# Query and key parts stored once in opposite orders, and the first loads of two attention stages spread over projection and attention

**Profiler page.** The page is one execution under the profiler, slowest core; times in us unless marked ns, Lnnn a source line. Parts: engine busy times, 40 slices in busy tenths (PEclk is TensorE's granted clock), DMA queues, the critical chain, the costliest instruction groups (busy, mean ns, idle before and its releaser), DMA issues. The chain is left out here.

```text
span 3277.1 us, 69838 instructions
## 1 busy us (share of the span) xinstructions
PE 2552.4 (78%) x20225; PEld 1822.6 (56%) x20225; DVE 2129.2 (65%) x4755; ACT 1623.2 (50%) x3623; POOL 770.0 (23%) x1097
## 2 busy tenths in 40 slices
PE   3657859999998677999449999997767999983281
PEld 2334533459887333999237777766444666652260
DVE  5967875237788522777756666647877888854266
ACT  1546513332264333776535666651554777762153
POOL 0001100000000365555432222200341222213660
PEclk7989979999999787999779999998888999996696
DMA  3094100111181011222494565600095665610123
GB/s 103 0 225 134 39 13 24 34 42 51 46 153 58 29 47 47 69 70 66 171 240 55 68 71 71 71 2 1 1 273 65 72 71 71 71 45 22 57 85 109
DMA packets 316151, 241.10 MB, mean 74 GB/s; under 512 B 27068, under 2 KB 297836, under 8 KB 315692
## 3 DMA queue, kind: packets, MB, share of 16 engines
q1 hardware_dynamic: 288248, 202.91, 31.3%
q0 software_dynamic: 19072, 28.28, 3.0%
q10 hardware_dynamic: 8704, 8.39, 0.9%
HBM read 139.83 MB, written 96.51 MB: 72 GB/s over the span
## 5 line engine op out<-in xcount | busy, mean ns | idle before, releaser
L2619 ACT ACTIVATE h_pt<-h_ps 128x384 f32<-128x384 f32 (+1 forms) x1024 | 543.5, 545 | 278.1 <-PE h_ps L2528 143.5
L2365 DVE TENSOR_REDUCE h_nm<-h_ps 128x4 f32<-128x1024 f32 (+1 forms) x448 | 539.4, 1220 | 153.5 <-PE h_ps L2499 62.2
L1900 POOL DMA_INDIRECT results<-e_y,e_ykey x208 | 221.2, 1064 | 177.2 <-DVE e_y L1889 158.0
L2547 PE MATMUL h_ps_o<-h_pt,h_vp 128*32 128x256 f32 (+1 forms) x4096 | 246.8, 358 | 1.3 <-ACT h_pt L2619 1.3
L1857 DVE TENSOR_SCALAR e_wt<-w 128x1156 f32 (+1 forms) x208 | 140.0, 674 | 165.3 <-PEq L1626 87.8
L1947 ACT ACTIVATE e_hid<-e_ps_h,e_wt 128x128 f32<-128x128 f32 x688 | 203.4, 369 | 24.5 <-PE e_ps_h L1921 16.2
L1921 PE MATMUL e_ps_h<-e_hT,e_wt 128*128 128x128 f32 x1376 | 195.0, 281 | 15.6 <-ACT e_hT L1942 7.9
L1929 PE MATMUL e_ps_o<-e_wt,e_hid 128*128 128x128 f32 x1376 | 193.4, 278 | 9.5 <-issue 4.9
L2533 PE MATMUL h_ps<-h_sq,h_sk 128*128 128x256 bf16 x1024 | 193.4, 275 | 9.2 <-ACT h_pt L2619 4.4
L1704 POOL DMA_INDIRECT sorted_rows<-e_row,e_pos x128 | 124.6, 974 | 275.1 <-DVE e_row L1682 214.4
L2470 PE MATMUL h_ps<-h_sk,h_sq 128*128 128x256 bf16 x1024 | 154.8, 274 | 43.5 <-DVE h_identb L2347 36.3
(11 more groups left out here) (457 smaller groups left out, 6257.9 us busy)
## 6 DMA issues: line engine op xcount, KB each, us to landing
h_sk<-k_stack SPq DMA_DIRECT2D x192, 128.0 KB
q_stack<-p_parts SPq DMA_DIRECT2D x64, 256.0 KB, 3.2
h_sq<-q_stack SPq DMA_DIRECT2D x64, 256.0 KB
sorted_rows<-pad SPq DMA_DIRECT2D x26, 520.0 KB, 10.2
e_xt<-sorted_rows SPq DMA_DIRECT2D x104, 130.0 KB
e_got<-results SPq DMA_DIRECT2D x24, 512.0 KB, 4.6
k_stack<-p_parts SPq DMA_DIRECT2D x32, 384.0 KB, 3.0
b_tz<-ktab SPq DMA_DIRECT2D x32, 256.0 KB, 7.2
```

Source lines behind the costliest of these rows:

```text
L1900: gp.indirect_dma_start(ys[:, :], bass.IndirectOffsetOnAxis(ap=key[m // 4][:, m % 4:m % 4 + 1], axis=0), y[m][:, :], None).then_inc(return ...
L2365: dve.tensor_reduce(to, got, AX, ALU.max, negate=True).then_inc(s["mx"].sem, 1)
L2547: ins = pe.matmul(ps_o[32 * j:32 * (j + 1), q0:], vp[u % 2][:, t, head(HG * g + j), :], pt[g % 2][:, j, t * SEQ:(t + 1) * SEQ - q0], start ...
L2619: act.activation(pt[g % 2][:, j, :], ps_2[:, h % 2, 0:SW], ACT.Exp, scale=scale).then_inc(s["ex"].sem, 1)
```

**Timings so far.**

| | us |
|---|---|
| median of three runs | 3284.22 |
| profiled execution, its own time | 3279.96 |
| its span | 3277.1 |
| PE busy | 2552.4 (78%) |
| DVE busy | 2129.2 (65%) |
| ACT busy | 1623.2 (50%) |
| POOL busy | 770.0 (23%) |

**Computes.**

```python
# third layer: x is (32, 256, 128)
Q = ((x @ W_dq) @ W_uq).reshape(Bx, Sx, 16, 8)
c_kv = x @ W_dkv
K, V = (c_kv @ W_uk), (c_kv @ W_uv)        # each reshaped as Q
scores = jnp.einsum('bqhd,bkhd->bhqk', Q, K) / math.sqrt(8)
scores = jnp.where(causal, scores, -jnp.inf)
attn = jax.nn.softmax(scores, axis=-1)
out = jnp.einsum('bhqk,bkhd->bqhd', attn, V).reshape(Bx, Sx, 128) @ W_o
# last layer: the same without the mask, q, k, v from x @ wi.T + bi
```

**Change tried.** The query's parts are kept as high, middle, low and the key's as low, middle, high, and both are stored once, in one transfer each. The six row groups of a block are then runs of three, two and one parts, so that a block takes six transfers in place of five (with the clearing of the maxima's rows, seven in place of six). In the projection, the first block is loaded after unit 5's stores and the second after the last store; the attention's own queue loads the values of four blocks, then the third block, and the fourth once the first maxima have moved. The fills of the value buffers move from VectorE to GpSimd, TensorE's wait for VectorE's remaining preparations moves one step later, and ten products that nobody reads are put behind the projection's last ones.

```diff
-HEAD_LOADS = 6
-HI, MID, LOW = 1, (0, 2), (2, 0)
+HEAD_LOADS = 7
+HI, MID, LOW = (0, 2), (1, 1), (2, 0)
...
-            for d, n in ((q_stack, 5), (k_stack, 3)))
+            for d, n in ((q_stack, 3), (k_stack, 3)))
...
                         staggered(pe, NU, S, (2, project), (1, turn), (2, project_v))
+                        dense_products(pe, ps_t, 10, P + SEQ)
...
-                            for a in range(2):
-                                sp.dma_start(q_to[:, 2 * a:2 * a + 2, :], parts[j][:, 0, a:a + 1, :].to_broadcast([P, 2, U])
-                                             ).then_inc(s["stored"][j].sem, 16)
-                            sp.dma_start(q_to[:, 4, :], parts[j][:, 0, 2, :]).then_inc(s["stored"][j].sem, 16)
+                            sp.dma_start(q_to, parts[j][:, 0, :, :]).then_inc(s["stored"][j].sem, 16)
...
-                        staggered(sp, NU, S, (0, store))
-                        for j in range(SLOTS * SEQ // U):
-                            sp.wait_ge(*s["stored"][j].now(0, PARTS))
-                            sp.wait_ge(*s["v_stored"][j].now(0, 16))
-                        for u in range(SLOTS):
+
+                        def load_first(u):
+                            sp.wait_ge(*s["stored"][0].now(0, PARTS))
                             load(sp, u, u, first_in[tag.replace("p", "h")][u])
                             clear_maxima(sp, u, first_in[tag.replace("p", "h")][u])
+
+                        for n in range(NU):
+                            store(n, n % S, n // S)
+                            if n == NU // 3:
+                                load_first(0)
+                        load_first(1)
...
-                    k_set = n_chain[0] + 8
+                    k_set = n_chain[0] + 2
...
                         for b in range(SLOTS):
                             load_values(b, b, first_v[tag])
+                        for b in range(2, SLOTS):
+                            if b == 3:
+                                sp.wait_ge(maxima_in[tag], 48)
+                            load(sp, b, b, first_in[tag][b])
+                            clear_maxima(sp, b, first_in[tag][b])
                         run(sp, step)
...
                     def _(dve):
-                        for n in range(2):
-                            link(dve, dve.memset(vp[n][:, :, :, :], 0.0))
-                            for half in range(2):
-                                link(dve, dve.memset(vp[n][:, :, half:NH:2, 16 * half + HD:16 * half + HD + 1], 1.0))
...
                     def _(gp):
+                        for n in range(2):
+                            gp.memset(vp[n][:, :, :, :], 0.0).then_inc(vp_set[tag], 1)
+                            gp.wait_ge(vp_set[tag], 3 * n + 1)
+                            for half in range(2):
+                                gp.memset(vp[n][:, :, half:NH:2, 16 * half + HD:16 * half + HD + 1], 1.0).then_inc(vp_set[tag], 1)
+                        gp.wait_ge(vp_set[tag], 6)
                         gp.wait_ge(chained, k_set)
...
                     def _(pe):
-                        pe.wait_ge(chained, k_set)
                         pe.wait_ge(ones_in, 16 * SLOTS)
...
-                                if b == 2:
-                                    pe.wait_ge(first_in[tag][3], 16 * HEAD_LOADS)
...
                         def step(b, u, r, first, turn, body, tail):
+                            if isinstance(b, int) and b == -1:
+                                pe.wait_ge(chained, k_set)
...
+                            if isinstance(b, int) and b == 0:
+                                pe.wait_ge(first_in[tag][3], 16 * HEAD_LOADS)
...
-            two = 2 * HD
-            sp.dma_start(heads_in["sq"][u][0:2 * two, :, :], q_rows[0:2 * two]).then_inc(up, 16)
-            for n, part in ((0, 1), (1, 1), (2, 0)):
-                sp.dma_start(heads_in["sk"][u][n * two:(n + 1) * two, :, :], k_rows[part * HD:part * HD + two]).then_inc(up, 16)
-            sp.dma_start(heads_in["sq"][u][2 * two:KR, :, :], q_rows[3 * HD:5 * HD]).then_inc(up, 16)
+            for first, n in ((0, 3), (3, 2), (5, 1)):
+                rows = slice(first * HD, (first + n) * HD)
+                sp.dma_start(heads_in["sq"][u][rows, :, :], q_rows[0:n * HD]).then_inc(up, 16)
+                sp.dma_start(heads_in["sk"][u][rows, :, :], k_rows[(3 - n) * HD:3 * HD]).then_inc(up, 16)
```

More of the change, by code:

```diff
@@ L214, in build @@
         maxima_in = {t: sem(f"{t}_maxima_in") for t in ("h2", "h3")}
+        vp_set = {t: sem(f"{t}_vp_set") for t in ("h2", "h3")}
         first_v = {t: sem(f"{t}_first_v") for t in ("h2", "h3")}
@@ L315, in build @@
                                                ("mid", 2), ("lo", 1), ("lo_gp", last), ("v", 1), ("vc", 1))},
-            stored=[SlotSignal(pool, f"{t}_stored{j}", 64, j, 3) for j in range(3)],
+            stored=[SlotSignal(pool, f"{t}_stored{j}", 32, j, 3) for j in range(3)],
             v_stored=[SlotSignal(pool, f"{t}_v_stored{j}", 16, j, 3) for j in range(3)])) for t, last in (("p2", 2), ("p3", 1))}
@@ L2111, in project @@
                 S = 3
-                PARTS = 4 * 16
+                PARTS = 2 * 16
                 nrm = [sb(f"{tag}_nrm{j}", [P, UT, P], stack=st) for j in range(S)]
@@ L2133, in split @@
                                 if w["b"] is None:
-                                    dve.tensor_tensor(rest[j][:, m, :], ps_qk[j][:, m, :], parts[j][:, m, HI, :],
+                                    dve.tensor_tensor(rest[j][:, m, :], ps_qk[j][:, m, :], parts[j][:, m, HI[m], :],
                                                       ALU.subtract).then_inc(s["r1"].sem, 1)
@@ L2137, in split @@
                                     dve.scalar_tensor_tensor(rest[j][:, m, :], ps_qk[j][:, m, :], w["b"][m],
-                                                             parts[j][:, m, HI, :], ALU.add, ALU.subtract
+                                                             parts[j][:, m, HI[m], :], ALU.add, ALU.subtract
                                                              ).then_inc(s["r1"].sem, 1)
@@ L2212, in first_part @@
                                 if w["b"] is None:
-                                    ins = act.activation(parts[j][:, m, HI, :], ps_qk[j][:, m, :], ACT.Copy)
+                                    ins = act.activation(parts[j][:, m, HI[m], :], ps_qk[j][:, m, :], ACT.Copy)
                                 else:
-                                    ins = act.activation(parts[j][:, m, HI, :], ps_qk[j][:, m, :], ACT.Identity, bias=w["b"][m])
+                                    ins = act.activation(parts[j][:, m, HI[m], :], ps_qk[j][:, m, :], ACT.Identity, bias=w["b"][m])
                                 ins.then_inc(s["hi"].sem, 1)
```

**After the run.** Run time went up by 1.7%.

The kernel after takes 3336.73 us (median of 9 runs, 3334.16 to 3362.38) against 3285.03 us before (median of 10 runs): a ratio of 1.017, 95% interval 1.0147 to 1.0194. It is slower by 52 us. The profiled execution took 3339.5 us, its span is 3337.6 us.

What follows compares the result with a forecast made beforehand. It took a serial hand-over between projection and attention as the bound: 24.7 and 26 us, together 51 off 3284.2, give 3233; with 1 to 2 us per stage back, 3236 us, range 3224 to 3251.

Steps and rivals of the forecast that it cites:

- The hole between projection and attention: From projection's last store to attention's first product: one block's load there instead of four gains 24.7 us, then 26 us.
- the issue of that load: On SyncE in the hole: issuing one block's load takes 4.74 us, ending at about 1688.8.
- The steady blocks: Attention's 64 blocks: no cost in the forecast sum; later landing of loads was named only as a risk.
- the strongest way to the other side: Attention blocks: six runs instead of five land loads later, 1 us in each of 64, 3297 us; slower: chance 0.04.
- What comes back at the seams: Projection and first attention blocks: early load and two late loads compete for transfers, costing 1 to 2 us per stage.

**Why the prediction was wrong.**

- **Main cause.** The kernel after took 3336.73 us, the one before 3285.03. It is slower because a block's load, cut into runs of 24, 16 and 8 rows issued in that order, takes 10.4 us on the transfer engines in place of 7.9, with the same bytes. A block of the attention hides about 9.2 us of load, by our estimate; beyond that TensorE waits at the block's first maximum product. The 58 blocks behind the first three of each stage take 435.9 + 434.1 us in place of 403.1 + 392.6, 74 us more. With the same transfers, but the 16-row run issued ahead of the 24-row run, the load takes 9.2 us, those blocks 403.5 + 396.7, and the kernel 3251.17 us, beside 3274.82 for the kernel before on the same chip.

- **The hole between projection and attention: right, and a little over-sized.** The forecast gave 24.7 and 26 us of gain for keeping only one block's load between the last store and the first product. From last unit to first maximum the traces show 39.6 to 16.3 and 41.1 to 17.5 us, 23.3 and 23.6 us. Part of the difference is the issue of that load: the forecast took 4.74 us from the old cut, and with one transfer more it lasts from 1698.79 to 1703.83 + 0.72, 5.8 us. With the old format kept and only the loads and fills moved, the kernel took 3247.30 us, ratio 0.988, which lies inside the forecast's range of 3224 to 3251: this half of the change works alone.

- **The steady blocks: the step that failed.** The forecast was 3236 us, and its sum put the new cut of the loads at nothing: it took for granted that a load of the same bytes lands as before. It had the later landing only as the strongest way to the other side, 1 us in each of 64 blocks, 3297 us, and left slower a chance of 0.04. That size was what came, with 32.8 / 29 = 1.1 us a block in the first attention and 41.5 / 29 = 1.4 in the second. The reason it gave, six runs in place of five, was not the one: six even runs of 16 rows cost 0.0 and 0.05 us a block, and the uneven cut in its order costs the rest. The trace of before held the warning: a load busy for 7.9 of 13.9 us, needed at the start of the next block, and going at 200 to 300 GB/s in the opening 32-row transfer and at about 105 in the 16-row ones behind it. The rate was not one figure for all shapes, and the change altered the shapes.

- **What comes back at the seams: mis-sized.** The forecast gave 1 to 2 us per stage. The projections are 5.0 and 4.4 us longer and the first to third block 8.3 and 5.1. The early load holds up the projection's stores: ScalarE waited once for 5.2 us in the first and once for 9.2 us in the second for a part buffer whose store was late, where the kernel before shows no such wait in the first and eight, 5.3 us together, in the second; with the new format alone and no early load these waits are 1.1 us in all. And at the start of the first attention TensorE stood 7.20 us until the first maxima's rows had landed, which were under way beside the third block's load. With three even runs of 16 rows these seams are +1.7, +2.4, +1.1 and +0.3 us, so most of it, too, is the slow load:

```profile
ACT p_parts L2215 <- DMA k_stack<-p_parts: 5.2, 1, 5.2
...
ACT p_parts L2217 <- DMA k_stack<-p_parts: 9.2, 1, 9.2
...
1727.90 0.39 PE L2532 MATMUL h_ps<-h_sq,h_sk 128*128 128x256 bf16 x1 [7.20 <-DMA h_sq<-h_mT]
```

  (The waits of the first projection, those of the second, and one line of TensorE's timeline, all of the kernel after.)

- **What doesn't explain it.** One transfer more per block does not: six runs of 16 rows gave 13.9 and 13.6 us a block, 3246.71 us in all. The packets of the busiest transfer engine do not: a load of two runs of 24 rows for query and key, which puts as many on it as the change (counted by the rule cited below), took 7.2 us. A fixed price per transfer does not: splitting the 16-row runs into 8-row ones, eight transfers, added 0.4 us. The rows of the 16-row run do not: at rows 32 to 47 the load still took 10.4 us.

- **What stays open.** Why 16 rows behind 24 go at some 52 to 93 GB/s, when 16 behind 16 go at about 105 and 24 behind 24 at about 147, isn't settled. In these slices the share of the 16 engines is nine tenths or more in all but one, so they hold packets but finish them slowly: over 23 blocks of the kernel after, the median packet of this stretch (2.3 to 5.0 us behind the load's first) takes 129 ns at 65 GB/s, and with three even runs (2.3 to 7.0 us) 88 ns at 104 GB/s.

The Trainium skill's page "DMA: Bandwidth & Descriptors", section "Why a DMA increments its semaphore by 16 and not by 1", says that a transfer runs on the largest number of engines, at most 16, that divides the slowest dimension of both sides, so 24 rows run on 12 and 8 rows on 8. The traces agree in order: the mean share of the engines is 1.26 in 3 us of even 16-row runs, 0.76 in 3 us of 24-row runs and 0.64 in 3.8 us of 8-row runs behind 24 (a share above 1 says that packets overlap).

The Trainium skill's page "SBUF — State Buffer", section "Door 1: The DMA port swizzle", says that the rate depends on how many of the 16 memory ports the rows reach; by its table 8, 16, 24 and 32 rows reach 2, 4, 6 and 8. The traces agree in the even sequences: about 105 GB/s for 16 rows and about 147 for 24, some 25 GB/s a port; the 65 GB/s of 16 rows behind 24 are below what that alone would give.

**What to carry to other kernels.**

Before cutting a load into other pieces, read from the trace how fast each piece of the present cut moves and how much of the load the work hides: here the load before had 1.3 us of slack, and one order of the new cut stayed within it (3251 us) while the other did not (3337 us). Time the halves of a change apart: the moved loads alone gave 0.988, the new format alone 1.029, and their sum hid both. Where transfers of unlike row counts share a queue, try their order, since swapping two entries of one loop was worth some 85 us here.

**What the runs showed of the hardware.**

- The rate of a transfer into few rows went with its rows, in packets of 512 bytes: about 105 GB/s for 16 behind 16 and 147 for 24 behind 24. Runs of 8 were seen only behind 24 (about 59 GB/s), and 32 rows only as the opening of a load (200 to 300 GB/s), where single slices with 16-row runs also reached 182 to 217. Two runs of 24 rows for query and key beat three of 16: 7.2 against 9.0 us for the same 786 KB.
- The order of transfers on one queue changes how long all of them take: 24, 16, 8 takes 10.4 us and 16, 24, 8 takes 9.2, with equal packets.
- Issue on SyncE isn't the measure of a load: in the kernel before, the issue of a block's transfers spans 4.9 us beside the 7.9 that their packets take, and in the kernel after 6.4 beside 10.4.
